# Routing weights spread over partitions by DMA inside SBUF instead of by selection matmuls

## The edit

The selection matmuls, their matrix and its two loads are gone. ScalarE copies the 16 rows of a chunk's routing weights from PSUM into `SCX`, to partitions 0, 32, 64 and 96 on; SyncE then issues two DMAs a spread, SBUF to SBUF, each of which reads one row in its four copies and writes it to 64 partitions, into one of three buffers in turn. Silu and Relu write back into their PSUM bank, and VectorE multiplies the spread with the up bank first and the result with the gate bank right after (before, a block later). A bank of the gate is free when that second product is done. FFN2 has four gate banks in place of two. Routing's last step comes one block earlier in FFN0 and two in FFN2. The loads of weights are issued by SyncE between the spreads.

```diff
+                for q in range(4):
+                    i = nc.scalar.activation(SCX[32 * q:32 * q + NH, :], R[2 * NH:3 * NH, :], ACT.Copy)
+                i.then_inc(weights_row, 1)
                 nc.scalar.activation(SCT[:, bass.ds(c % 2 * CH, CH)], R[:, :], ACT.Copy)\
                     .then_inc(weights_sb, 1)
...
-            8: {0: (0, 4), 1: (1, 5), 2: (11, 2), 3: (6, 3, 7), 4: (8,), 6: (9,), 7: (10,)},
+            8: {0: (0, 4), 1: (1, 5), 2: (11, 2), 3: (6, 3, 7), 4: (8,), 5: (9,), 6: (10,)},
...
-                nc.scalar.activation(act_out(f, n), G[n % 2][:, :], ACT.Silu).then_inc(act_done, 1)
+            bank_ = first_bank(f, n)[:, :]
...
+                nc.scalar.activation(bank_, bank_, ACT.Silu).then_inc(act_done, 1)
...
-                nc.tensor.matmul(spread_bank(f, c, b), WE[:, o:o + P], SCT[:, bass.ds(c % 2 * CH, CH)],
-                                 start=True, stop=True).then_inc(spread_full, 1)
...
-                nc.vector.tensor_tensor(MO[n % 2], AO[n % 2], U[n % 2][:, :], ALU.mult).then_inc(mul_done, 1)
+                    other = spread_wait(v, f, c, b)
+                nc.vector.tensor_tensor(MO[n % 2], other, U[n % 2][:, :], ALU.mult).then_inc(mul_done, 1)
...
-                    nc.vector.tensor_tensor(hidden(f, n), src, spread_bank(f, c, b), ALU.mult).then_inc(h_ready, 1)
+                    other = MO[n % 2] if f.gate else spread_wait(v, f, c, b)
+                    nc.vector.tensor_tensor(hidden(f, n), other, first_bank(f, n)[:, :], ALU.mult).then_inc(h_ready, 1)
...
+            def spread(f, c, b):
+                g_ = spread_no(f, c, b)
+                if b == 0:
+                    sp.wait_ge(weights_row, f.router0 + c + 1)
...
+                if g_ >= 3:
+                    f2 = FFNS[(g_ - 3) // (8 * NC)]
+                    c2, s2 = divmod((g_ - 3) % (8 * NC), 8)
+                    n2 = block_no(f2, c2, s2 * f2.spread_every + f2.spread_every - 1)
+                    sp.wait_ge(h_ready if deep_of(f2) else mul_done, n2 + 1)
+                for h_ in range(2):
+                    r_ = 2 * (b // f.spread_every) + h_
+                    sp.dma_start(SPB[g_ % 3][64 * h_:64 * h_ + 64, :], bcast(SCX[r_::32, :].unsqueeze(1), [4, NH, CH]))\
+                        .then_inc(spread_loaded[g_ % 3], 16)
```

More of the change, by code:

```diff
@@ L99, in pieces @@
         for name in names:
-            kind = "exact" if name in EXACT_AT else "split"
-            at, n = (EXACT_AT if kind == "exact" else SPLIT_AT)[name]
+            if name in EXACT_AT:
+                continue
+            kind = "split"
+            at, n = SPLIT_AT[name]
             for k in range(0, n, PIECE):
@@ L161, in build @@
         WL = sb("WL", [P, NSPLIT], F32R)
-        WE = sb("WE", [P, NEXACT], F32R)
+        SCX = sb("SCX", [P, CH])
+        SPX = sb("SPX", [P, CH])
         WR = sb("WR", [P, NRAW])
@@ L273, in build @@
         weights_sb = sem("weights_sb")
+        weights_row = sem("weights_row")
         y_full = sem("y_full")
@@ L282, in build @@
         mul_done = sem("mul_done")
-        spread_full = sem("spread_full")
+        spread_loaded = [sem(f"spread_loaded{k}") for k in range(3)]
         act_done = sem("act_done")
@@ L492, in front_dve @@
                     i = nc.vector.tensor_tensor(cut_(sc2, k, 1), src_(k), cut_(sc2, k, 0), ALU.subtract)
+                whole = SC2[:, :, 2 * NH:3 * NH].rearrange("p t (e d) -> p t e d", d=D_)
+                for k in parts:
+                    i = nc.vector.tensor_copy(whole[:, k, :, 0] if D_ == 1 else whole[:, k.start, :, :], src_(k))
                 i.then_inc(weights_tok, 1)
@@ L555, in front_act @@
                 a.wait_ge(weights_t, r + 1)
+                for g_ in range(max(8 * r - 3, 0), 8 * r):
+                    a.wait_ge(spread_loaded[g_ % 3], 32 * (g_ // 3 + 1))
+                for q in range(4):
+                    i = nc.scalar.activation(SCX[32 * q:32 * q + NH, :], R[2 * NH:3 * NH, :], ACT.Copy)
+                i.then_inc(weights_row, 1)
                 nc.scalar.activation(SCT[:, bass.ds(c % 2 * CH, CH)], R[:, :], ACT.Copy)\
@@ L810, in block_no @@
             return f.block0 + f.blocks * c + b
-        AO = [buf[0], buf[1]]
         MO = [buf[2], buf[3]]
@@ L818, in build, with first_bank, spread_no, spread_wait @@
         MADE_H, MADE_L = (w_[:, _end - 2 * CH:_end] for w_ in (WH, WL))
-        AO4, HO4 = [buf[k] for k in range(4)], [buf[4 + k] for k in range(4)]
+        HO4 = [buf[4 + k] for k in range(4)]
         HI4 = [rbuf[0][:, :], rbuf[1][:, :], MADE_H[:, 0:CH], MADE_H[:, CH:2 * CH]]
         LO4 = [rbuf[2][:, :], rbuf[3][:, :], MADE_L[:, 0:CH], MADE_L[:, CH:2 * CH]]
-        SP2, Y2 = [SP[:, :], U[1]], [Y[:, :], U[0]]
+        G4, Y2 = [G[0], G[1], SP[:, :], U[1]], [Y[:, :], U[0]]
+        SPB = [buf[0], buf[1], SPX[:, :]]
         def deep_of(f):
             return f is FFN2
-        def act_out(f, n):
-            return AO4[n % 4] if deep_of(f) else AO[n % 2]
+        def first_bank(f, n):
+            return G4[n % 4] if deep_of(f) else G[n % 2]
+        def spread_no(f, c, b):
+            return f.spread0 + f.spread * c + b // f.spread_every
+        def spread_wait(eng, f, c, b):
+            g_ = spread_no(f, c, b)
+            eng.wait_ge(spread_loaded[g_ % 3], 32 * (g_ // 3 + 1))
+            return SPB[g_ % 3]
         def hidden(f, n):
@@ L838, in parts @@
             return (HI4[n % 4], LO4[n % 4]) if deep_of(f) else (rbuf[n % 2][:, :], rbuf[2 + n % 2][:, :])
-        def spread_bank(f, c, b):
-            return SP2[b // f.spread_every % 2] if deep_of(f) else SP[:, :]
         def sum_bank(f, c):
@@ L898, in ffn_weights @@
                     pe.wait_ge(piece_ready, READY_AT[name])
-            pe.wait_ge(piece_ready, READY_AT["sel16"])
             if f.experts == 8:
@@ L904, in ffn_first @@
             n = block_no(f, c, b)
-            if in_stage(f, c, b, 2):
-                pe.wait_ge(act_done, n - 1)
-            mm3(G[n % 2][:, :], wh(f.up, b * P), (chunk(XH, c, PAD), chunk(XL, c, PAD)), True, True)\
+            if deep_of(f):
+                if in_stage(f, c, b, 4):
+                    pe.wait_ge(h_ready, n - 3)
+                elif b >= 2:
+                    body_start(pe, f.tail, 0)
+            elif in_stage(f, c, b, 2):
+                pe.wait_ge(h_ready, n - 1)
+            mm3(first_bank(f, n)[:, :], wh(f.up, b * P), (chunk(XH, c, PAD), chunk(XL, c, PAD)), True, True)\
                 .then_inc(first_full, 1)
@@ L919, in ffn_activate @@
             a.wait_ge(first_full, n + 1)
-            if f.gate:
-                if in_stage(f, c, b, 2):
-                    a.wait_ge(mul_done, n - 1)
-                nc.scalar.activation(act_out(f, n), G[n % 2][:, :], ACT.Silu).then_inc(act_done, 1)
-            else:
[L925 to L928, removed]
+            bank_ = first_bank(f, n)[:, :]
+            if b == f.plain_block:
+                a.wait_ge(h_ready, n - 1)
+                nc.scalar.activation(MO[n % 2], bank_, ACT.Silu).then_inc(act_done, 1)
+            elif f.gate:
+                nc.scalar.activation(bank_, bank_, ACT.Silu).then_inc(act_done, 1)
+            else:
+                nc.scalar.activation(bank_, bank_, ACT.Relu, bias=raw("b1_2", b, 1)).then_inc(act_done, 1)
         def taken_early(f, c, b):
@@ L975, in down @@
                     if f.experts == 8:
+                        pe.wait_ge(weights_sb, f.router0 + c + 1)
                         s = SCT[:, bass.ds(c % 2 * CH, CH)]
@@ L992, in ffn_pe @@
                     hook(LATE_ROUTE)
-                for at_ in lagged(f, c, b, 1 if f.gate else 0):
-                    spread(*at_)
                 for at_ in lagged(f, c, b, f.lag):
@@ L1002, in ffn_pe @@
                         pe.wait_ge(phase_weights, 2)
-                        pe.wait_ge(act_done, f.block0 + NC * f.blocks)
+                        pe.wait_ge(h_ready, f.block0 + NC * f.blocks - 2)
                         lin_phases(pe, 0)
@@ L1061, in gate @@
                 n = block_no(f, c, b)
-                v.wait_ge(act_done, n + 1)
                 v.wait_ge(second_full, n + 1)
@@ L1065, in gate @@
                     v.wait_ge(h_ready, n - 1)
-                nc.vector.tensor_tensor(MO[n % 2], AO[n % 2], U[n % 2][:, :], ALU.mult).then_inc(mul_done, 1)
+                if b == f.plain_block:
+                    v.wait_ge(act_done, n + 1)
+                    other = MO[n % 2]
+                else:
+                    other = spread_wait(v, f, c, b)
+                nc.vector.tensor_tensor(MO[n % 2], other, U[n % 2][:, :], ALU.mult).then_inc(mul_done, 1)
             def weigh(c, b):
                 n = block_no(f, c, b)
-                v.wait_ge(mul_done if f.gate else act_done, n + 1)
+                v.wait_ge(act_done, n + 1)
+                if f.gate:
+                    v.wait_ge(mul_done, n + 1)
                 if deep_of(f):
@@ L1076, in weigh @@
                     v.wait_ge(hl_ready, n - 2)
```

(77 more changed lines are left out.)

## What the kernel has to compute

```python
# FFN of layer 0: 16 experts of 64 hidden units, top 4 (layer 1: top 2 by sigmoid, and a shared expert)
scores = jnp.einsum('tk,tke->te', topk_w, one_hot)      # one weight per token and expert
g = jnp.einsum('th,ehi->tei', x, w1)
u = jnp.einsum('th,ehi->tei', x, w3)
act = jax.nn.silu(g) * u
expert_out = jnp.einsum('tei,eih->teh', act, w2)
out = jnp.einsum('teh,te->th', expert_out, scores)
# FFN of layer 2: 8 experts of 256 hidden units, top 2
h = jax.nn.relu(jnp.einsum('nd,edh->enh', xf, W1) + b1[:, None, :])
y = jnp.einsum('enh,ehd->end', h, W2) + b2[:, None, :]
out = jnp.einsum('end,ne->nd', y, comb)
```

## Where the time went without the edit

| | us |
|---|---|
| median of the runs | 819.47 |
| the profiled execution, its time | 817.46 |
| the profiled execution, its span | 815.6 |
| TensorE busy | 716.5 (88%) |
| VectorE busy | 616.0 (76%) |
| ScalarE busy | 531.9 (65%) |
| GpSimd busy | 380.9 (47%) |
| granted TensorE clock, mean | 0.937 |
| data moved by DMA | 11.67 MB |

### Profiler output for the unedited kernel

How to read it: one execution, slowest core, us unless ns; L and a number is a source line. 1 busy time by engine, 2 the same in 40 slices (tenths; PEclk the granted TensorE clock), 3 DMA queues, 4 the chain that set the end, 5 groups by cost and what they waited for, 6 DMA issues and landing times.

```text
span 815.6 us, 12167 instructions
## 1 busy us (share of the span) xinstructions
PE 716.5 (88%) x4018; PEld 469.1 (58%) x4018; DVE 616.0 (76%) x1441; ACT 531.9 (65%) x834; POOL 380.9 (47%) x394
## 2 busy tenths in 40 slices
PE   3989899878888799999778999989899899997877
PEld 2767677546555477867556777753333333333666
DVE  6887886665666667787667679989988868886784
ACT  5355456757474656555636676777788867877675
POOL 5727756421432145554229977754333325521330
PEclk9989999968797899999869999999999989999999
DMA  4200000100101000000001000000000000000001
GB/s 141 82 13 18 14 16 14 43 27 15 39 2 34 1 2 1 1 1 1 0 2 39 1 2 0 1 1 0 1 1 1 1 0 1 1 1 1 2 0 53
DMA packets 9614, 11.67 MB, mean 14 GB/s; under 512 B 720, under 2 KB 5712, under 8 KB 9552
## 3 DMA queue, kind: packets, MB, share of 16 engines
q1 hardware_dynamic: 9552, 10.89, 4.6%
HBM read 9.84 MB, written 1.05 MB: 13 GB/s over the span
## 4 chain that ended last, share of the span: by engine, by line
PE 49%; DVE 19%; POOL 12%; ACT 11%; issue 8%; DMA 0%; DVEq 0%; ACTq 0%; POOLq 0%
POOL rbuf L1109 3%; PE y_bank L767 3%; PE up_banks L1417 3%; PE gate_banks L767 2%; PE y_bank L769 2%; POOL WL L2350 2%; PE y_bank L768 2%; PE gate_banks L769 2%; PE gate_banks L768 2%; PE up_banks L767 2%; PE up_banks L769 2%; PE gate_banks L1404 2%; PE route_bank L1881 2%; PE up_banks L768 2%; POOL small L509 2%
## 5 line engine op out<-in xcount | busy, mean ns | idle before, releaser
L1109 POOL TENSOR_TENSOR rbuf<-B,rbuf 128x512 fp32r<-128x512 f32 x96 | 124.2, 1296 | 82.4 <-ACT rbuf L1025 81.7
L1066 DVE TENSOR_TENSOR B<-B,up_banks 128x512 f32<-128x512 f32 x68 | 46.5, 684 | 40.3 <-PE up_banks L769 22.6
L923 ACT ACTIVATE B<-gate_banks 128x512 f32<-128x512 f32 x68 | 40.6, 598 | 54.2 <-PE gate_banks L769 53.0
L1082 DVE TENSOR_TENSOR B<-B,spread_bank 128x512 f32<-128x512 f32 x96 | 64.8, 679 | 12.8 <-issue 4.9
L1025 ACT ACTIVATE rbuf<-B 128x512 fp32r<-128x512 f32 x100 | 62.5, 625 | 12.6 <-DVE B L1082 9.6
L767 PE MATMUL gate_banks<-XH,WH 128*128 128x512 f32 x152 | 67.0, 441 | 0.0
L769 PE MATMUL gate_banks<-XH,WL 128*128 128x512 f32 x152 | 62.6, 412 | 0.0
L768 PE MATMUL gate_banks<-XL,WH 128*128 128x512 f32 x152 | 62.5, 411 | 0.0
L508 POOL TENSOR_SCALAR small<-small 128x4 f32<-128x4 f32 x32 | 8.1, 252 | 112.8 <-DVE small L398 112.4
L927 ACT ACTIVATE B<-gate_banks,WR 128x512 f32<-128x512 f32 x64 | 43.9, 688 | 23.8 <-PE gate_banks L769 23.2
L1939 ACT ACTIVATE B<-B,VEC 128x1024 f32<-128x1024 f32 x48 | 54.9, 1143 | 0.0
(11 more groups left out here) (381 smaller groups left out, 2179.1 us busy)
## 6 DMA issues: line engine op xcount, KB each, us to landing
STG<-in_w_split SPq DMA_DIRECT2D x27, 256.0 KB, 2.7
X<-in_x SPq DMA_DIRECT2D x4, 256.0 KB, 5.4
out<-X SPq DMA_DIRECT2D x4, 256.0 KB, 2.3
WR<-in_w_raw SPq DMA_DIRECT2D x1, 524.5 KB, 3.9
STG<-in_w_exact SPq DMA_DIRECT2D x2, 256.0 KB, 2.8
STG<-in_w_split SPq DMA_DIRECT2D x5, 64.0 KB, 1.9
STG<-in_w_split SPq DMA_DIRECT2D x1, 192.0 KB, 2.4
STG<-in_w_split SPq DMA_DIRECT2D x1, 128.0 KB, 2.1
```

What stands on the lines that cost most here:

```text
L1066: nc.vector.tensor_tensor(MO[n % 2], AO[n % 2], U[n % 2][:, :], ALU.mult).then_inc(mul_done, 1)
L1082: nc.vector.tensor_tensor(hidden(f, n), src, spread_bank(f, c, b), ALU.mult).then_inc(h_ready, 1)
L1109: e_.tensor_tensor(lo, hidden(f, n), hi.bitcast(F32), ALU.subtract).then_inc(hl_ready, 1)
```

## Measured

Change in run time: +24.6%.

The changed kernel takes 1020.33 us (median of 11 runs, 1017.39 to 1028.92) against 821.61 us (median of 10) before: a ratio of 1.2457, 95% interval 1.2409 to 1.2506. It is 199 us slower.

A forecast was written before the change was run, and what follows sets the result against it. It took TensorE to bound the two gated FFNs, and GpSimd beside TensorE the third; spread DMAs at 4.3 us would stretch the stages by 90 us to 909 us. It predicted a little under, 900 us, range 796 to 965.

The forecast's parts named there:

- Rate of the spreads, 60 GB/s or 4.3 us: Spread DMAs reading four partitions: if four of sixteen engines or as few source lanes carry each, 60 GB/s, 4.3 us a spread.
- Three buffers cannot hide a rate: In the three routed FFNs, three spread buffers cannot hide slow DMAs, so the stages stretch by 90 us.
- 32 x (1.2 + 1.0 + 0.6) = 90 us: Stretch of the three routed FFNs: 32 spreads each, at 4.3 us instead of one per 3.06, 3.31 and 3.72 us.
- The starts of the stages: At the start of an FFN the first spread needs four copies and a DMA, some 3 to 5 us.
- the case of hidden DMAs: Whole kernel, if the spread DMAs hide behind other work: 819 - 20 - 6 + 10 = 803 us.
- the 909 us: Whole kernel with the stages stretched by 90 us and the saved matmuls counting for nothing.
- ScalarE's 12 x 4 x 0.6 = 29 us of copies: ScalarE gains four copies a chunk, 29 us in all, while it has about 40% idle.
- The 20 us of matmuls saved: TensorE loses 96 selection matmuls at 0.21 us each, 20 us.
- The discount from 909 to 900 us: Whole kernel: the forecast was set a little under the full price of 909 us, at 900 us.
- The rival of a hidden DMA at 800 us: Four engines at 63 ns a packet need 2.0 us a spread, under every interval: 800 us; faster by over 2% had 0.23.

## Looking back

### Why the prediction was right in direction and wrong in size

The forecast was 900 us, range 796 to 965, slower being the likeliest; the kernel took 1020.33 us.

The change spreads each pair of rows of routing weights by two DMAs inside SBUF, each of which reads four partitions sixteen times. The main cause of the slowdown is where these four source partitions lie, at r, r + 32, r + 64 and r + 96. So placed, 128 KB take 2.4 to 2.5 us (53 GB/s) and a spread of two DMAs 4.8 to 5.0 us, where a stage before needed one every 2.9 to 3.9 us (93.7, 91.3 and 124.3 us for 32). With the same DMAs reading partitions 4 apart the kernel took 876.34 us, 144 us less; with no spread DMAs at all 847.97 us. In both kernels with the DMAs four of the sixteen DMA engines carry each one; a 2 KB packet takes 152 ns in the median with the sources 32 apart and 84 ns with them 4 apart, and stretches of spreads alone move 53 and 100 GB/s.

The Trainium skill, page "SBUF — State Buffer", section "Door 1: The DMA port swizzle (why `[64,N]` ≈ `[32,N]`)", maps partitions to 16 DMA ports: adding 32 stays on the same port, adding 64 goes to the cluster's other one, and within 32 partitions each group of four has a port of its own. By that rule the four copies lie behind two ports and the four partitions 4 apart behind four; the 144 us between these kernels agree with it. The same section gives 27.2 GB/s a port, which would make 2.4 us a DMA behind two ports, an estimate from the page; the trace agrees, with 2.4 to 2.5 us, or 26 to 27 GB/s for each of two ports.

- Rate of the spreads, 60 GB/s or 4.3 us: this step failed in size. It is 53 GB/s, 4.8 to 5.0 us a spread. That it came so near is partly luck. The forecast took a quarter of the rate of two loads (192 KB more took 0.8 us), for four of sixteen engines or as few lanes of SBUF. Four engines do carry each DMA, but with the sources 4 apart four engines move 100 GB/s; the other half is lost by where the sources lie.
- Three buffers cannot hide a rate, and the stages stretch to it: right. The three stages took 163.8, 162.1 and 166.9 us.
- The price of that, 32 x (1.2 + 1.0 + 0.6) = 90 us: too small by 58 us for the rate and by 35 us for the turnovers. A stage pays only what a spread takes beyond the 3.1 to 3.7 us that it had before, so 0.6 us more for each of 96 spreads turn 90 us into 148. And the forecast took 32 spreads in one unbroken row, while the rows sit in one tile that may be rewritten only when the last DMA has landed. At each of three turnovers inside a stage the DMA engines stand still for 3.4 to 4.2 us, 35 us in nine, a term that the forecast did not have. With a second tile for the rows the kernel took 983.89 us, 36 us less.
- The starts of the stages: 3 to 5 us each were named for the case of hidden DMAs and left out of the 909 us. The trace has 28 us more outside the stages, 27 of them before the first and between them. 148 + 35 + 28 = 211 us are the growth of the span, 211.5 us. How the 28 us come about was not tested.
- ScalarE's 12 x 4 x 0.6 = 29 us of copies would hide in its idle 40%: wrong. Without DMAs, dropping the copies took the kernel from 847.97 to 824.00 us. In the changed kernel the copies stand on the chain inside the turnovers, so these 24 us are no further term beside the 211. The idle share was an average; the four copies come in a row in front of Silu and the high part, on a chain through GpSimd to TensorE that has no slack of 2.4 us.
- The 20 us of matmuls saved: not seen. Without DMAs and copies the kernel still took 824.00 us against 817.93 before. TensorE waited 25.1 us for VectorE's last routing step (5.4 before), which now ends in a copy that the change added, and 17.9 us for the low part (6.1 before): work taken off TensorE turned into waits. Which part of the new order brings these was not settled; putting the routing steps back, without the DMAs, gave 843.97 us in place of 847.97, with overlapping intervals.
- The discount from 909 to 900 us, "a little under the full price", had no term behind it and the wrong sign.
- The rival of a hidden DMA at 800 us: wrong twice. It gave four engines 63 ns a packet, a mean in which 5712 of 9552 packets are under 2 KB. The 2 KB packets of the kernel before took 84 ns in the median, and with four sources 32 apart one takes 152 ns. And even with no DMA the rest of the change is at 847.97 us.

### What to carry to other kernels

When a DMA reads few partitions many times, ask how many engines carry it and where its sources lie. Four sources 32 apart gave 53 GB/s and four sources 4 apart 100 GB/s, both with four engines; 64 sources read once gave 205 GB/s with sixteen. Take the rate from the bytes moved in a stretch, not from the pace of the issues: here SyncE issued every 2.1 us while a DMA took 2.4 to 2.5. A single staging tile stops the queue at every turn, 3.4 to 4.2 us here, so price rate and turnover separately. An idle share of 40% did not hide four instructions in a row, 2.4 us, in front of work that another engine was waiting for.

### What the runs showed of the hardware

- An issue on SyncE is not free when the DMA engines are behind: 0.52 us onto an empty queue, 2.1 us each from the third on, and the 256 KB loads of weights among them 1.98 us against 0.33 us before.
- With the same packets and number of source partitions, moving the sources from 32 apart to 4 apart took 58 ns off the mean engine time of each 2 KB packet and about doubled the rate, from 53 to 100 GB/s.
- With the same bytes, a DMA that reads 4 partitions sixteen times had 4 closing packets and a DMA-engine share of 0.26, and one that reads 64 partitions once had 16 and a share of 0.93: four engines against sixteen.
- Stages that wait for DMAs get a lower TensorE clock: 0.76 in the first FFN against 0.96 before, a mix of the levels of 1.2 and 2.4 GHz, with waits of TensorE of up to 6.3 us for the low part that GpSimd makes. TensorE was busy 111.71 us in that stage's window, with 47 fewer matmuls, against 91.55 us before.
